# Relative terms of an attention layer: three pairs of heads per matmul, four remainders, terms stored by part

### What does this kernel compute?

```python
Rh = _get_rel_pos(rel_pos_h, h, h)
Rw = _get_rel_pos(rel_pos_w, w, w)
r_q = q.reshape(b * NH, h, w, HD)
rel_h = jnp.einsum('bhwc,hkc->bhwk', r_q, Rh)
rel_w = jnp.einsum('bhwc,wkc->bhwk', r_q, Rw)
attn = attn.reshape(b * NH, h, w, h, w) + rel_h[:, :, :, :, None] + rel_w[:, :, :, None, :]
attn = attn.reshape(b * NH, hw, hw)
attn = jax.nn.softmax(attn, axis=-1)
out = jnp.einsum('bqk,bkd->bqd', attn, v)
```

### What does the change do?

In `relative` the queries of three pairs of heads lie beside each other, a matmul has 3 x 48 columns, and a PSUM tile holds three units (24 tiles in place of 72). ScalarE copies this tile as a whole to a float32 tile in SBUF, `terms`, from which the first part is copied and the remainder subtracted, unit by unit. The remainders are in a ring of four. The work goes batch by batch, first in column order, then in row order; the queries of both batches are loaded at the start. In DRAM the terms lie as head, part, position, token, and a store covers three heads. `relative_attention` reads that layout with more loads of fewer partitions each: 17 in place of 7 for the terms of the keys' side and 10 in place of 9 for the scores.

```diff
     HEADS = 128 // D3
-    N = B * NH3 // HEADS
+    NP = NH3 // HEADS
+    ROWS = 8
+    NBLK = H // ROWS
+    GROUPS = [(b, s) for b in range(B) for s in (1, 0)]
+    HALVES = 2
+    RESTS = 4
+    N = len(GROUPS) * NBLK * NP
     with Phase(nc, "re") as ph:
         rel = ph.sb("rel", [128, 2, 2 * H - 1, HEADS])
-        qs = ph.sb("qs", [128, 2, L])
-        p = [[ph.sb(f"p{a}{r}", [HEADS * H, 2, L], BF16) for a in range(3)] for r in range(2)]
-        rest = ph.sb("rest", [HEADS * H, 2, 8, H])
-        ps = [ph.psum(f"ps{r}", [HEADS * H, 8, H]) for r in range(2)]
-        s_rel, s_mm, s_p0, s_rest, s_p1, s_p2 = (ph.sem(n) for n in "rel matmul part0 rest part1 part2".split())
-        s_q = [ph.sem(f"q{r}") for r in range(2)]
+        qs = ph.sb("qs", [128, B, NP, L])
+        p = [[ph.sb(f"p{a}{r}", [HEADS * H, NP, L], BF16) for a in range(3)] for r in range(2)]
+        rest = ph.sb("rest", [HEADS * H, RESTS, ROWS, H])
+        ps = ph.psum("ps", [HEADS * H, 2, ROWS, 256])
+        terms = ph.sb("terms", [HEADS * H, 2, ROWS, NP * H])
+        s_rel, s_mm, s_terms, s_p0, s_rest, s_p1, s_p2 = (ph.sem(n) for n in "rel matmul terms part0 rest part1 part2".split())
+        s_q = [ph.sem(f"q{b}") for b in range(B)]
         s_out = [ph.sem(f"out{r}") for r in range(2)]
-        NC = 12
-        STORES = 3 * HEADS * (NBX + 2)
+        W_STORES, H_STORES = 3 * HEADS, 3 * HEADS * HALVES
         def by_column(ap):
             return ap.rearrange("p (r b y x) -> p b x r y", b=NBX, y=BY, x=BX)
-        def at(r, a, m):
-            if m < NC // 2:
-                return rows_first(p[r][a][:, 0, m * BROW:(m + 1) * BROW])
-            c = m - NC // 2
-            return by_column(p[r][a][:, 1, :])[:, c // 2, 8 * (c % 2):8 * (c % 2) + 8]
-        def of(ap, m):
-            return ap.rearrange("p k (b x) -> p k b x", b=NBX) if m < NC // 2 else \
-                ap.rearrange("p k (r y) -> p k r y", y=BY)
+        def unit(n):
+            g = n % NP
+            blk = n // NP % NBLK
+            group = n // NP // NBLK
+            return group, GROUPS[group][1], blk, g
+        def at(a, n):
+            group, s, blk, g = unit(n)
+            ap = p[group % 2][a][:, g, :]
+            if s == 0:
+                return rows_first(ap[:, blk * BROW:(blk + 1) * BROW])
+            return by_column(ap)[:, blk // 2, ROWS * (blk % 2):ROWS * (blk % 2) + ROWS]
+        def of(ap, n):
+            return ap.rearrange("p k (r y) -> p k r y", y=BY) if unit(n)[1] else \
+                ap.rearrange("p k (b x) -> p k b x", b=NBX)
+        def terms_of(n):
+            group, s, blk, g = unit(n)
+            return of(terms[:, n // NP % 2, :, g * H:(g + 1) * H], n)
         with nc.Block() as block:
             @block.sync
             def _(sp):
                 sp.dma_start(rel[:, :, :, :], relw).then_inc(s_rel, 16)
-                q_v = q.rearrange("(h p) n -> h p n", p=128)
-                for r in range(2):
-                    sp.dma_start(qs[:, r, :], q_v[r]).then_inc(s_q[r], 16)
-                for h in range(N):
-                    r = h % 2
-                    if h + 2 < N:
-                        sp.wait_ge(s_mm, NC * (h + 1))
-                        sp.dma_start(qs[:, r, :], q_v[h + 2]).then_inc(s_q[r], 16)
-                    for s in range(2):
-                        sp.wait_ge(s_p2, NC * h + NC // 2 * (s + 1))
+                q_v = q.rearrange("(b g p) n -> b p g n", b=B, p=128)
+                for b in range(B):
+                    sp.dma_start(qs[:, b, :, :], q_v[b]).then_inc(s_q[b], 16)
+                for group, (b, s) in enumerate(GROUPS):
+                    r = group % 2
+                    base = NBLK * NP * group
+                    dst = rel_h if s == 0 else rel_w
+                    pieces = HALVES if s == 0 else 1
+                    for i in range(pieces):
+                        sp.wait_ge(s_p2, base + NBLK * NP * (i + 1) // pieces)
+                        part = slice(i * L // pieces, (i + 1) * L // pieces)
                         for a in range(3):
-                            for g in range(HEADS):
-                                head = HEADS * h + g
-                                rows = p[r][a][g::HEADS, s, :]
-                                if s == 0:
-                                    n = HALF * BY
-                                    for half in range(2):
-                                        sp.dma_start(rel_h[head, half, n * a:n * (a + 1), :],
-                                                     rows[n * half:n * (half + 1), :]).then_inc(s_out[r], 16)
-                                else:
-                                    for bx in range(NBX):
-                                        sp.dma_start(rel_w[head, bx, BX * a:BX * (a + 1), :],
-                                                     rows[BX * bx:BX * (bx + 1), :]).then_inc(s_out[r], 16)
-                for r in range(2):
-                    sp.wait_ge(s_out[r], 16 * STORES * (N // 2))
+                            for e in range(HEADS):
+                                sp.dma_start(dst[NH3 * b + e:NH3 * (b + 1):HEADS, a, :, part].rearrange("g y n -> y g n"),
+                                             p[r][a][e::HEADS, :, part]).then_inc(s_out[r], 16)
+                sp.wait_ge(s_out[0], 16 * B * W_STORES)
+                sp.wait_ge(s_out[1], 16 * B * H_STORES)
             @block.tensor
             def _(pe):
@@ -1943,63 +1953,75 @@
                     return rel[:, s, H - 1 - pos:2 * H - 1 - pos, :].rearrange("p c g -> p (c g)")
-                for h in range(N):
-                    r = h % 2
-                    pe.wait_ge(s_q[r], 16 * (h // 2) + 16)
-                    for m in range(NC):
-                        s, n = m // (NC // 2), NC * h + m
-                        if n >= 2:
-                            pe.wait_ge(s_rest, n - 1)
-                        for k in range(8):
-                            pos = 8 * (m % (NC // 2)) + k
-                            at_q = rows_first(qs[:, r, m * BROW:(m + 1) * BROW])[:, k] if s == 0 else \
-                                by_column(qs[:, r, :])[:, pos // BX, pos % BX]
-                            last = pe.matmul(of(ps[m % 2][:, :, :], m)[:, k], table(s, pos), at_q,
+                for group, (b, s) in enumerate(GROUPS):
+                    if s == 1:
+                        pe.wait_ge(s_q[b], 16)
+                    for blk in range(NBLK):
+                        i = NBLK * group + blk
+                        if i >= 2:
+                            pe.wait_ge(s_terms, i - 1)
+                        for k in range(ROWS):
+                            pos = ROWS * blk + k
+                            if s == 0:
+                                at_q = qs[:, b, :, blk * BROW:(blk + 1) * BROW]\
+                                    .rearrange("p g (b y x) -> p y g b x", b=NBX, y=BY)[:, k]
+                            else:
+                                at_q = qs[:, b, :, :].rearrange("p g (r b y x) -> p b x g r y", b=NBX, y=BY, x=BX)[:, pos // BX, pos % BX]
+                            last = pe.matmul(ps[:, i % 2, k, 0:NP * H], table(s, pos), at_q,
                                              start=True, stop=True, skip_group_check=True)
                         last.then_inc(s_mm, 1)
             @block.scalar
             def _(act):
-                for h in range(N):
-                    r = h % 2
-                    if h >= 2:
-                        act.wait_ge(s_out[r], 16 * STORES * (h // 2))
-                    for m in range(NC):
-                        act.wait_ge(s_mm, NC * h + m + 1)
-                        act.activation(at(r, 0, m), of(ps[m % 2][:, :, :], m), ACT.Copy).then_inc(s_p0, 1)
+                def evict(i):
+                    act.wait_ge(s_mm, i + 1)
+                    if i >= 2:
+                        act.wait_ge(s_rest, NP * (i - 1))
+                    act.activation(terms[:, i % 2, :, :], ps[:, i % 2, :, 0:NP * H], ACT.Copy).then_inc(s_terms, 1)
+                def high(n):
+                    group, s, blk, g = unit(n)
+                    if n % (NP * NBLK) == 0 and group >= 2:
+                        act.wait_ge(s_out[group % 2], 16 * (H_STORES if group % 2 else W_STORES) * (group // 2))
+                    act.wait_ge(s_terms, n // NP + 1)
+                    act.activation(at(0, n), terms_of(n), ACT.Copy).then_inc(s_p0, 1)
+                evict(0)
+                for i in range(N // NP):
+                    high(NP * i)
+                    if i + 1 < N // NP:
+                        evict(i + 1)
+                    for g in range(1, NP):
+                        high(NP * i + g)
             @block.vector
             def _(dve):
                 def split(n):
-                    h, m = n // NC, n % NC
                     dve.wait_ge(s_p0, n + 1)
-                    if n >= 2:
-                        dve.wait_ge(s_p2, n - 1)
```

(43 more changed lines are left out.)

### What did one profiled run look like?

How to read it: one execution, slowest core, us unless ns; L and a number is a source line. 1 busy time by engine, 2 the same in 40 slices (tenths; PEclk the granted TensorE clock), 3 DMA queues, 4 the chain that set the end, 5 groups by cost and what they waited for, 6 DMA issues and landing times. The chain is left out here.

```text
span 9224.8 us, 122867 instructions
## 1 busy us (share of the span) xinstructions
PE 7596.3 (82%) x39156; PEld 3426.5 (37%) x39156; DVE 6840.0 (74%) x13876; ACT 4377.4 (47%) x8904; POOL 1593.4 (17%) x1376
## 2 busy tenths in 40 slices
PE   4955777776886899999999999953686999999994
PEld 2522333332544233333333333321365444444432
DVE  3868999998345688888888888839743666666662
ACT  0264333332323788888888888811032223232330
POOL 0004777775222000000000000004133000000000
PEclk9967999999986799999999999976885999999996
DMA  4146666666145011111011111041244434343415
GB/s 167 47 164 187 194 194 195 194 192 195 53 168 176 1 31 31 32 31 30 18 31 31 32 31 32 4 189 46 109 166 117 81 74 91 72 92 70 94 38 188
DMA packets 407149, 897.15 MB, mean 97 GB/s; under 512 B 139159, under 2 KB 243087, under 8 KB 379986
## 3 DMA queue, kind: packets, MB, share of 16 engines
q1 hardware_dynamic: 401394, 882.99, 33.5%
q10 hardware_dynamic: 5184, 7.08, 0.2%
HBM read 651.30 MB, written 238.57 MB: 96 GB/s over the span
## 5 line engine op out<-in xcount | busy, mean ns | idle before, releaser
L2381 DVE TENSOR_REDUCE at_nmax<-at_ps 128x1 f32<-128x464 f32 (+1 forms) x2160 | 1370.8, 635 | 320.1 <-PE at_ps L2205 309.8
L2310 ACT ACTIVATE at_junk<-at_ps,at_nmax 128x464 bf16<-128x464 f32 (+1 forms) x2160 | 1393.5, 645 | 367.8 <-DVE at_nmax L2381 338.8
L2355 DVE SCALAR_TENSOR_TENSOR at_w<-at_ps,at_e 128x464 f32<-128x464 f32 (+1 forms) x2160 | 1352.3, 628 | 22.3 <-PE at_ps L2205 21.6
L2306 ACT ACTIVATE at_e<-at_ps 128x464 f32<-128x464 f32 (+1 forms) x2160 | 1180.2, 547 | 118.9 <-PE at_ps L2205 115.8
L2739 ACT ACTIVATE at_w<-at_ps 128x768 f32<-128x768 f32 x648 | 524.9, 810 | 1344.0 <-PE at_ps L2668 1343.9
L793 POOL TENSOR_TENSOR ss_read<-ss_state,ss_cb 128x768 f32<-128x768 f32 x576 | 1042.1, 1809 | 146.5 <-DVE ss_state L920 109.9
L2776 DVE TENSOR_REDUCE at_nmax<-at_ps 128x1 f32<-128x384 f32 x1296 | 682.6, 554 | 399.4 <-PE at_ps L2642 341.1
L865 ACT ACTIVATE ss_ps<-ss_dt,ss_a_rate 128x768 f32<-128x768 f32 x576 | 521.3, 905 | 917.7 <-DVE ss_state L920 912.0
L2205 PE MATMUL at_ps<-at_ka,at_qa 96*128 96x464 bf16 (+1 forms) x2160 | 808.0, 374 | 100.2 <-ACT at_junk L2310 57.6
L828 PE MATMUL ss_ps<-ss_read,ss_idn 128*128 128x512 f32 (+1 forms) x2304 | 840.1, 489 | 34.3 <-POOL ss_read L793 34.3
L2205 PE MATMUL at_ps<-at_qa,at_ka 99*128 99x464 bf16 (+1 forms) x2160 | 787.4, 365 | 50.5 <-ACT at_e L2306 41.9
(11 more groups left out here) (229 smaller groups left out, 11137.1 us busy)
## 6 DMA issues: line engine op xcount, KB each, us to landing
ss_cb<-c_rows SPq DMA_DIRECT2D x1152, 192.0 KB, 3.4
split<-qk_p SPq DMA_DIRECT2D x72, 576.0 KB, 6.4
plain<-qk_y SPq DMA_DIRECT2D x24, 1152.0 KB, 4.2
at_rel<-rel_h SPq DMA_DIRECT2D x108, 216.0 KB
at_xs<-split SPq DMA_DIRECT2D x36, 576.0 KB
at_xs<-split SPq DMA_DIRECT2D x36, 432.0 KB
at_rel<-rel_w SPq DMA_DIRECT2D x72, 216.0 KB
gn_x<-x SPq DMA_DIRECT2D x6, 2304.0 KB, 16.3
```

Source lines behind the costliest of these rows:

```text
L2306: act.activation(e[:, (NC * (tb + k) + c) % EB, 0:chunks[c][1]], bank(SCORE_B, tb + k, c), ACT.Exp).then_inc(s_keys_exped, 1)
L2310: act.activation(junk[:, (NC * (ta + k) + c) % NA, 0:chunks[c][1]], bank(SCORE_A, ta + k, c), ACT.Exp, bias=nmax[:, ta + k, c:c + 1], accu ...
L2355: dve.scalar_tensor_tensor(w[:, t % WB, part(c)], bank(GATE, t, c), 1.0, e[:, (NC * t + c) % EB, 0:chunks[c][1]], ALU.mult, ALU.mult, accu ...
L2381: dve.tensor_reduce(nmax[:, ta + k, c:c + 1], bank(SCORE_A, ta + k, c), AX.X, ALU.max, negate=True).then_inc(s_max_taken, 1)
```

### How long did it take before?

| | before |
|---|---|
| median of 3 runs | 9226.28 us (9221.01 to 9229.33) |
| the profiled execution's own time | 9226.6 us |
| its span | 9224.8 us |
| TensorE busy | 7596.3 us, 82% |
| VectorE busy | 6840.0 us, 74% |
| ScalarE busy | 4377.4 us, 47% |
| GpSimd busy | 1593.4 us, 17% |
| granted TensorE clock, mean | 0.917 |
| stage of the relative terms | 6842.2 to 7095.4 us |

### Did it help?

The kernel now needs 0.7% less time.

| | before | after |
|---|---|---|
| median | 9223.65 us (9220.86 to 9229.33, 4 runs) | 9159.39 us (9153.78 to 9165.11, 4 runs) |
| ratio, 95% interval | | 0.993 (0.9918 to 0.9942) |
| the profiled execution's own time, its span | 9226.6, 9224.8 us | 9156.15, 9154.4 us |
| TensorE, VectorE busy in the whole span | 7596.3, 6840.0 us | 7498.4, 6905.5 us |
| ScalarE, GpSimd busy in the whole span | 4377.4, 1593.4 us | 4395.6, 1614.1 us |

The medians differ by 64 us. The stage is bounded by the first DMA issue of `relative` and the first of `relative_attention` (before 6842.17 and 7095.41 us, after 6836.15 and 7027.20 us). It accounts for 62.1 us. The profiled execution after also came to the stage 6.0 us earlier, through code that is the same in both. Over the six traces of this study the stage starts at 6836.2 to 6842.2 us in two clusters, though the phases before it are unchanged.

What follows compares the result with a forecast made beforehand. TensorE was taken to bound row order, and the two-remainder ring's serial subtraction, cast and GpSimd subtraction column order. 230 to 157 us, then 73 - 21, gave about 52 us less: 9175 us, range 9150 to 9212 us.

Steps and rivals of the forecast that it cites:

- column order from 3.8 to 2.6 us a unit: Relative-terms stage, column order: four remainders let the engines overlap, 2.6 us a unit for 3.8, 94 us in all.
- the rival in which the two engines still alternate: Column order: VectorE and GpSimd still take turns, nearly 3.7 us a unit, only about 12 us gained, 9214 us; no separate chance.
- row order from 2.6 to 1.7 us a unit: Relative-terms stage, row order: passes of 144 columns at about 0.32 us, 1.7 us a unit for 2.6, about 63 us.
- the 72 units: Relative-terms stage, 36 units in each order: 157 us in place of about 230 us.
- the 7 put down for filling the pipe and the last stores: Relative-terms stage: filling the longer pipe and the last stores cost about 7 us more.
- the later start, 12 us: Relative-terms stage: TensorE waits for a whole batch's queries, three tiles at 6.1 us each, starting some 12 us later.
- the last stores: End of the relative-terms stage: counted as a loss, within about 7 us shared with filling the longer pipe.
- 11 more DMA issues a unit in the attention stage cost nothing: Attention stage: SyncE waits about 31 us a unit for the turned bias, so the extra issues should cost nothing.
- The 2 us for the first loads: Start of the attention stage: the first loads cost about 2 us more.
- The strongest way to slower: Attention stage: extra issues delay the bias row, 11 x 0.5 us x 36, about 200 us, 9375 us; slower had 0.04.

### Why was the prediction right?

The kernel took 64 us less (9159 us); forecast were 52 us less, 9175 us, and a range of 9150 to 9212 us that holds it. The forecast named the right bound for each order and the part of the change that lifts it. That the sum came so near is in part luck, since its terms were off by up to 13 us each in opposite directions.

**The main cause.** The stage of the relative terms shrank from 253.2 to 191.1 us, and two parts of the change each lifted the bound of one half of it. In column order (36 of 72 units) VectorE's subtraction and cast and GpSimd's subtraction took turns, 3.8 us a unit, because a ring of two remainders didn't let VectorE go ahead; four remainders brought 2.97 us. In row order (the other 36) TensorE set 2.56 us a unit; matmuls for three pairs of heads need 4.15 us for three units at the same granted clock of 0.50, 1.4 us each, and the pace fell to 1.46 us. TensorE's clock was higher in parts of the stage after, but at 1.4 us a unit it would have been off the path without that. Runs separate the ring from the rest. With the ring of four alone in the kernel before, the kernel took 9192.07 us for 9225.11, the stage 221.1 us: 32.1 us less, row order unchanged. With everything but the ring, 9209.45 us and a stage of 235.5 us: 17.7 us less, column order at 3.82 us as ever, row order at 1.92 us. Together they give 62.1 us, 12.3 more than the sum, since row order needs both: wide matmuls for the room, and the ring to use it. From 1.92 to 1.46 us is 16.6 us over 36 units; about 4 us of it are lost in column order, which takes 2.97 us here and 2.87 us with the ring alone. That it is the wide matmul, and no other part of the change, that lifts row order is read from the traces; it was not run alone.

**Step: column order from 3.8 to 2.6 us a unit.** The mechanism was right, the size too hopeful: 2.97 us. The forecast let VectorE and GpSimd overlap but for some disturbance. The cast and GpSimd's subtraction don't overlap: 0.97 and 1.84 us are 2.81 of the 2.97 us. Only VectorE's own subtraction lies for the most part beside other work, which is why a unit didn't stay at the 3.7 us of the rival in which the two engines still alternate. A cast of 0.97 us was recorded as 2.6 us, over nearly all of a GpSimd subtraction, and GpSimd's own 1.84 us as 2.07 us. With the cast rewritten as an operation of two SBUF inputs there was no overlap either (9185.15 us). The Trainium skill, "SBUF — State Buffer", section "Who interferes with whom", says that a VectorE copy or cast in a two-port mode, or a VectorE operation with two SBUF inputs, and a GpSimd operation that reads SBUF exclude each other whole. The trace agrees, with the cast ending about 0.8 us after GpSimd's subtraction in column order and 0.2 us in row order; in which mode the cast runs no trace shows.

**Step: row order from 2.6 to 1.7 us a unit.** Too careful: 1.46 us. A pass of 144 columns takes 0.26 us (4.15 us for 16, at a granted clock of 0.50), where 0.32 us was estimated by giving half of the old 0.16 us to the weight load. With TensorE out of the way the same exclusion sets the pace: 0.91 us of GpSimd's subtraction and the parts of cast and subtraction that can't lie beside it.

**Step: the 72 units.** From the first matmul to GpSimd's last subtraction the stage took 233.1 us before and 169.8 us after, 63.3 us less. The forecast was 73 us less some of the 7 put down for filling the pipe and the last stores. The errors of the two orders nearly cancel: 36 x (2.97 - 2.6) is 13 us that the forecast left out, 36 x (1.7 - 1.46) is 9 us that it had too many. It also wrote 63 us for 36 units of 1.7 us, which are 61. By the measured paces the units take 36 x 2.97 + 36 x 1.46, about 159 us; the other 10 of the 169.8 us are the filling of the pipe and the passages between the orders, against 4 us of such in the kernel before.

**Step: the later start, 12 us.** Mis-sized: 5.5 us (first matmul 11.6 us after the stage's first DMA issue, 6.2 us before). The load of three tiles of queries lands in 11.1 us, not in three times the 6.1 us of one.

**Step: the last stores.** They were put down as a small loss and are a gain: from GpSimd's last subtraction to the next stage it was 14.0 us and is 9.6 us. With 63.3 and the start, 63.3 - 5.5 + 4.4 is 62.2 us. Three variants of the changed kernel, all with the new stores (the ring back at two, no tile of terms, the cast as a maximum), have 9.6 to 10.4 us; the ring alone, with the old stores, 14.0 us.

**Step: 11 more DMA issues a unit in the attention stage cost nothing.** Right. SyncE's wait for the turned bias fell from 1138.3 to 971.3 us, 4.6 us a unit, so the issues filled slack; from the stage's end to the end of the span it was 2129.4 and is 2127.2 us. The 2 us for the first loads are small and not certain: the first matmul of that stage comes 40.3 us after its start before and 39.4 us after, but 41.2 to 42.1 us in the same three variants, which have the new loads too. From the stage's end to the end of the span they took 2129.2 to 2130.7 us. The strongest way to slower, 200 us through a late bias row, fell with this.

**What the forecast had not seen.** The tile of terms in SBUF, a named part of the change, is a loss. With the evictions gone and VectorE subtracting from PSUM the stage took 176.6 us for 191.1, the kernel 9138.19 us. The subtraction from `terms` has two SBUF inputs and holds GpSimd back, 1.16 us for 0.91 us in row order; from PSUM it doesn't. The same section of the Trainium skill states it: a VectorE instruction with at most one SBUF input outside the two-port modes doesn't contend with GpSimd. The trace agrees, with 0.91 us beside a running subtraction.

### What carries over to other kernels?

Where units of one stage have different bounds, cost each kind by itself and look for what each part of a change lifts; two parts can be worth more together than apart. When a deeper ring lets VectorE and GpSimd go at the same time, count a cast like this one, or a VectorE operation with two SBUF inputs, and GpSimd's SBUF work as serial, and leave one input of VectorE's operation in PSUM where it can be left. A recorded busy time that grows while the work stays the same, here 93 to 158 us, is a wait in disguise.

### What did the runs show of the hardware?

A unit written in column order, bf16 at a step of 32 bytes, costs about double or more on ScalarE, VectorE and GpSimd: ScalarE's copy 1.81 to 1.85 us against 0.49, VectorE's cast 0.97 to 1.03 against 0.35, GpSimd's subtraction 1.84 against 0.91 us. VectorE's subtraction, which only reads that pattern, takes 0.83 us against 0.55.

TensorE's granted clock in the stage was 0.50, the lower of its two levels (1.2 GHz of 2.4), through 253 us in which it was busy for 193 us, and 0.68 on average in the kernel after, where it was busy for only 95 of 191 us. What the higher level gives depends on the order in which the matmul reads its queries. Four windows show one PSUM tile of 16 passes each (the window, its length, busy time and count of PE, PEld, DVE, ACT and POOL, granted clock, DMA share, GB/s). First the kernel after, a tile in row order and one in column order:

```profile
6914.60:6918.90 4.30, 4.15 (x16) 3.75 (x16) 4.30 (x7) 2.31 (x5) 3.41 (x4) 0.50 1.00 305
6932.10:6936.30 4.20, 4.13 (x16) 2.76 (x16) 4.20 (x7) 3.53 (x4) 3.31 (x4) 1.00 0.49 161
```

Then the kernel without the tile of terms, again one in row order and one in column order:

```profile
6915.10:6917.40 2.30, 2.20 (x16) 1.96 (x16) 2.30 (x5) 0.97 (x2) 1.71 (x3) 1.00 1.03 321
6885.80:6890.10 4.30, 4.20 (x16) 3.79 (x16) 2.64 (x4) 3.23 (x2) 2.38 (x3) 0.50 0.00 0
```

A tile in row order falls from 4.15 to 2.20 us with the clock; one in column order takes 4.20 us at 0.50 and 4.13 us at 1.00. In column order the queries are read at a step of 64 bytes; that this step is the cause was not tried by itself. In the kernel after TensorE rested before each tile after the first five, so neither level set the pace there.
